# Cross-attention with a mixture of experts: keys projected once and placed by small transfers, value bias added by VectorE

## The chip, the cores and the metric

The kernel runs on one core of a Trainium2 chip (trn2). The metric is the device time of one execution in microseconds (us), the median of the runs shown. Profiles are of one execution each.

## The reference, cut to what matters

`x` is 4 x 1024 x 256 and the context 4 x 154 x 256. One layer of cross-attention (16 heads of 16) and one layer of eight experts, of which each token takes two:

```python
q = (layernorm(x) @ Wq.T + bq)          # heads of 16
k = (ctx @ Wk.T + bk); v = (ctx @ Wv.T + bv)
attn = softmax(q @ k.T / sqrt(16), axis=-1)
x = x + (attn @ v) @ Wo.T + bo
n = layernorm(x)
top_w, top_idx = top_k(softmax(n @ router_w + router_b), 2)
x = x + sum over the two experts e of w_e * gelu(n @ up_e.T) @ down_e.T
```

## The kernel before, in words

The program is written by hand, engine by engine, with semaphores. Each engine runs its own list in order; SP issues most of the transfers. There are three stages.

**Set-up.** SP loads the weights and the context. TensorE projects the keys for eight pairs of heads ("duos"), `keys(j)` at L606 to L615: for each duo a left operand `wk3` of 3 x 32 columns (the duo's 32 key columns three times, which VectorE copied out of `wk_sb` at L1285), two halves of the batch and two halves of the model width, so four fp32 matmuls of 96 x 308 for each of eight duos. A projection in fp32 shows as two records for each matmul. ScalarE takes each duo from PSUM with its bias as f16 (`take_keys`, L905), VectorE makes what f16 lost on the third group of 32 rows (L1274) and writes the duo twice into the packed operand `KP`, masked by `side` so that each head of the duo stands in its own half of the columns (L1278). `unmasked` and the PSUM banks alternate over two duos, so TensorE, ScalarE and VectorE wait for each other. GpSimd fills rows 96 to 127 of `KP` (L539) for the row maxima. Then `values(b)` (L618 to L633) projects the values of each of four batches into PSUM by five groups of two matmuls, each group closed by a matmul of one row of ones with the row of the bias (L631); ScalarE copies six pieces of each batch into `Vt` (L912, L915). The first pair of token tiles goes through layer norm (`ln1_stats` on VectorE, `rstd1` on GpSimd, `ln1_apply` on ScalarE), is turned (`turn_x`, L640) and projected (`project_q`, L649). SP places the packed queries of a pair by twelve small SBUF-to-SBUF transfers, `pack(p)`: eight at L390 for the f16 part, four at L393 for the rest.

**Attention.** 36 steps called `tick(n)` (32 tiles of 128 tokens and a drain). A tick computes the scores of tile n (`scores`, L662, whose row maxima VectorE takes at L1121), the shifted scores and exponentials of tile n-1 (L686, L956), the weighing of the values (L698), the turning and projection of tile n-2, and loads and splits a part of the experts' weights. The first score of tick 0 waits for the queries, `keys_done` and the attention weights; `v_done` is waited for only ahead of tick 1.

**Experts.** 71 blocks of 128 token rows are gathered, multiplied (L858, L872), and added to the output.

The list of SP around the change, as quoted here, sets what goes first:

```python
load_x(1)          # waits for ln1_step, i.e. ln1_apply(0) on ScalarE
pack(0)            # waits for q_hi, the f16 part of the queries
load_x(2)          # waits for ln1_apply(1)
```

and the list of ScalarE ends the set-up with

```python
for b in range(B):
    take_values(b)
ln1_apply(1)
take_xnT(1)
```

Of the kernel before, what the change touches and what calls it, by code (L numbers as in the profile page):

```python
# [110 lines left out]
def bass_xattn_moe(nc, x, ctxT, wqT, bq, wkT, bk, wvT, bv, woT, bo, wr, br, experts, cst_in, sel_in_dram, out):  # L111
    with ExitStack() as ctx:  # L112
# [26 lines left out]
        wk3 = rest[:, 1024:1024 + DC * DUOS * PACK].rearrange("p (c j r n) -> p c j r n", c=DC, j=DUOS, r=3)  # L139
# [9 lines left out]
        bkp = sb("bkp", [PACK, DUOS])  # L149
# [5 lines left out]
        side = sb("side", [P, 2])  # L155
# [23 lines left out]
        unmasked = early[:, 1500:1500 + B * SK].bitcast(F16).rearrange("p (w b k) -> p w b k", w=2, b=B)  # L179
# [65 lines left out]
        k_wide = sem("wk_repeated")  # L245
# [70 lines left out]
        def duo_in_psum(j):  # L316

            return banks[0:PACK, 2 * (j % 2):2 * (j % 2) + 2, 0:DUO].rearrange("p h (b k) -> p h b k", b=2)
# [16 lines left out]
        def _(sp):  # L335
# [14 lines left out]
            load_x(0)  # L350
            sp.dma_start(cst[:], cst_in).then_inc(cst_in_s, 16)
            for r in range(3):
                sp.dma_start(bkp[r * 32:(r + 1) * 32, :].rearrange("p (c a) -> p c a", c=DC),
                             bk.rearrange("(a p) c -> p c a", p=32), allow_slow_non_contiguous=True).then_inc(ctx_in, 16)
# [3 lines left out]
            sp.dma_start(bv_row[:], bv.unsqueeze(0)).then_inc(wv_in, 16)  # L358
            sp.dma_start(wo_sb[:], woT.rearrange("(c p) n -> p c n", p=P)).then_inc(wts_in, 16)
# [52 lines left out]

            load_x(1)
            pack(0)
# [189 lines left out]
        def _(pe):  # L604
            mm = nc.tensor.matmul

            def keys(j):

                if j > 1:
                    pe.wait_ge(k_lo, j - 1)  # L610
                for h in range(2):
                    for c in range(DC):
                        last = mm(banks[0:PACK, 2 * (j % 2) + h, 0:DUO], wk3[:, c, j].rearrange("p r n -> p (r n)"),
                                  ctx_sb[:, c, 2 * h:2 * h + 2, SHIFT:SHIFT + SK], start=c == 0, stop=c == DC - 1)
                last.then_inc(k_ps, 1)  # L615

            def values(b):
# [4 lines left out]
                for rows, at, keys_at, first, step in ((slice(0, P), 0, SHIFT, 0, 2), (slice(0, 32), P, SHIFT + KEY_SECOND, 0, 2),  # L622
# [5 lines left out]
                    for c in range(DC):  # L628
                        mm(o, ctx_sb[:, c, b, keys_at:keys_at + n], wv_sb[:, c, :].rearrange("p (h d) -> p h d", d=HD)[:, pick, :],
                           start=at == 0 and c == 0, stop=False, skip_group_check=True)  # L630
                    last = mm(o, one_row[0:1, 0:n], bv_row[:].rearrange("p (h d) -> p h d", d=HD)[:, pick, :],  # L631
                              start=False, stop=True, skip_group_check=True)
# [169 lines left out]
            pe.wait_ge(k_wide, DC)  # L802
            pe.wait_ge(ctx_in, 80)
            keys(0)
            keys(1)
            pe.wait_ge(cst_in_s, 16)
            turn_x(0)
            keys(2)
            keys(3)
# [3 lines left out]
            for j in range(4, DUOS):  # L813
                keys(j)
            pe.wait_ge(wv_in, 32)
            pe.wait_ge(init_done, 5)
            for f in range(2):
                mm(O[:, f * D:(f + 1) * D], one_row[:], bv_row[:], start=True, stop=True)
            for b in range(B):
                values(b)  # L820
            turn_x(1)
            pe.wait_ge(wts_in, 64)
            pe.wait_ge(keys_done, 2 * DUOS)
# [74 lines left out]
        def _(act):  # L898
            A = nc.scalar.activation

            def take_keys(j):
                act.wait_ge(k_ps, j + 1)
                if j > 1:
                    act.wait_ge(keys_done, 2 * (j - 1))
                A(both_halves(unmasked[0:PACK, j % 2]), duo_in_psum(j), ACT.Identity, bias=bkp[:, j:j + 1]).then_inc(k_hi, 1)  # L905

# [134 lines left out]
            for j in range(4, DUOS):  # L1041
                take_keys(j)
# [48 lines left out]
        def _(dve):  # L1091
# [211 lines left out]
            for j in range(4):  # L1303
                keys(j)
# [163 lines left out]
```

## Time and profile before

| | |
|---|---|
| median of 3 runs | 910.86 us (908.55 to 911.97) |
| time of the profiled execution | 902.86 us |
| its span, first to last instruction | 901.1 us |
| mean granted TensorE clock | 0.95 |
| busy in the span: TensorE | 794.4 us, 88% |
| VectorE, ScalarE, GpSimd | 447.4, 459.5, 524.3 us |
| first score matmul (end of set-up) | at 55.92 us |

The profile is read in stages: set-up to 55.9 us, attention to about 440, routing to 500, experts to the end. All times of rows are us from the start of the span. In rows, PE is TensorE's matmul, PEld its weight load, DVE VectorE, ACT ScalarE, POOL GpSimd and SPq the issuing of a transfer on SP. The granted clock has two levels, 1.00 (2.4 GHz) and 0.50 (1.2 GHz).

### The profile page before, as it was taken

What the parts mean: (1) busy time and instruction counts of PE and PEld (TensorE: products, weight loads), DVE (VectorE), ACT (ScalarE), POOL (GpSimd) and SP (SyncE); (2) the same over time, 40 slices, a digit from 0 to 9 for tenths busy, and PEclk for the clock granted to TensorE, in tenths of its full rate; (3) what the DMA queues carried; (4) which work ended last, traced back from release to release, by engine and by line L of the source; (5) the groups of instructions that cost most, each with busy time, mean ns of one, the idle gap of its engine ahead of it and who ended that gap; (6) DMA issues with size and microseconds to landing.
All of it is one profiled execution on the core that took longest, in us unless ns stands there. A gap on an engine that the chain in (4) does not pass through costs nothing. (4 is left out here: it accounts for less than half of the span.)

```text
span 901.1 us, 21091 instructions
## 1 busy us (share of the span) xinstructions
PE 794.4 (88%) x6218; PEld 543.6 (60%) x6219; DVE 447.4 (50%) x1237; ACT 459.5 (51%) x829; POOL 524.3 (58%) x691
## 2 busy tenths in 40 slices
PE   4969999999999999998300999999999999999995
PEld 2646666666666666666200566666666666666664
DVE  4534555585558566854350344444444444444442
ACT  2335666666665666655400554555455555555541
POOL 7001655557777777677684255654565565556553
PEclk9987999999999999999555999999999999999998
DMA  4011333333333333233511597999799899999993
GB/s 125 18 30 59 108 100 101 100 95 93 108 103 98 92 96 106 78 92 73 180 47 24 112 147 137 136 145 141 136 132 143 143 143 146 145 139 155 132 145 58
DMA packets 220989, 98.24 MB, mean 109 GB/s; under 512 B 172753, under 2 KB 211922, under 8 KB 220402
## 3 DMA queue, kind: packets, MB, share of 16 engines
q1 hardware_dynamic: 205154, 79.22, 42.4%
q0 software_dynamic: 15760, 18.05, 13.9%
q8 instruction: 43, 0.70, 0.4%
q14 instruction: 32, 0.26, 0.2%
HBM read 36.57 MB, written 18.03 MB: 61 GB/s over the span
## 5 line engine op out<-in xcount | busy, mean ns | idle before, releaser
L858 PE MATMUL banks<-W,lo 128*128 x852 | 198.0, 383 | 5.2 <-issue 4.3
L872 PE MATMUL banks<-W,SX 128*128 x1704 | 198.0, 273 | 1.3 <-DVE lo L1385 1.3
L872 PEld LDWEIGHTS banks<-W,SX 128*128 128x128 f16 x1704 | 166.1, 98 | 36.8 <-issue 3.4
L1378 DVE SCALAR_TENSOR_TENSOR area<-SX,area 128x512 f16<-128x512 f32 x142 | 98.5, 694 | 166.6 <-ACT area L1073 166.0
L1121 DVE TENSOR_REDUCE mx<-banks 128x2 f32<-128x308 f32 x256 | 116.0, 471 | 120.6 <-PE banks L662 120.0
L492 POOL TENSOR_TENSOR gate<-gate 128x1 f32<-128x1 f32 x174 | 83.4, 479 | 142.8 <-DMA out_dram<-lo,ids 37.7
L858 PEld LDWEIGHTS banks<-W,lo 128*128 128x128 f16 x852 | 83.8, 98 | 93.7 <-issue 11.6
L698 PE MATMUL banks<-SX,W 128*34 128x128 f32 x1536 | 130.0, 280 | 8.3 <-DVE attn L1143 4.6
L1069 ACT ACTIVATE SX<-banks 128x512 f32<-128x512 f32 x142 | 84.9, 598 | 72.3 <-PE banks L858 70.6
L698 PEld LDWEIGHTS banks<-SX,W 128*34 128x34 f32 x1536 | 87.3, 112 | 41.6 <-issue 24.1
L956 ACT ACTIVATE SX<-banks 128x512 f32<-128x512 f32 x160 | 91.6, 594 | 27.5 <-PE banks L686 25.9
L580 POOL DMA_INDIRECT out_dram<-lo,ids x54 | 86.5, 1601 | 32.1 <-issue 29.8
L1061 ACT ACTIVATE lo<-banks 128x256 f16<-128x256 f32 x71 | 27.2, 384 | 145.8 <-PE banks L846 145.8
L1073 ACT ACTIVATE area<-SX 128x512 f16<-128x512 f32 x142 | 89.4, 630 | 6.2
L686 PE MATMUL banks<-area,W 128*128 128x128 f16 (+1 forms) x768 | 84.0, 231 | 0.8 <-ACT area L971 0.8
L570 POOL DMA_INDIRECT hi<-n_dram,idg x71 | 73.4, 1033 | 11.2 <-issue 10.0
L524 POOL DMA_INDIRECT list_dram<-ent,pos x64 | 68.4, 1068 | 14.8 <-issue 14.4
L662 PE MATMUL banks<-W,area 96*128 96x308 f16 x256 | 72.6, 305 | 3.8 <-DVE mx L1121 3.0
L686 PEld LDWEIGHTS banks<-area,W 128*128 128x128 f16 (+1 forms) x768 | 50.0, 101 | 39.0 <-issue 10.1
L846 PE MATMUL banks<-cst,hi 128*128 128x128 f32 x142 | 27.8, 278 | 46.6 <-DMA hi<-n_dram,idg 44.3
L531 POOL TENSOR_SCALAR hi<-hi 128x512 f32<-128x512 f32 x24 | 36.1, 1503 | 46.9 <-ACT W L994 46.7
L531 POOL TENSOR_SCALAR lo<-lo 128x512 f32<-128x512 f32 x24 | 36.0, 1502 | 30.2 <-ACT W L994 30.0
(139 smaller groups left out, 991.3 us busy)
## 6 DMA issues: line engine op xcount, KB each, us to landing
area<-area SPq DMA_DIRECT2D x192, 32.0 KB
hi<-experts_dram SPq DMA_DIRECT2D x24, 256.0 KB, 3.2
lo<-experts_dram SPq DMA_DIRECT2D x24, 256.0 KB, 3.7
xt<-x_dram SPq DMA_DIRECT2D x16, 256.0 KB, 2.9
xr<-x_dram SPq DMA_DIRECT2D x32, 128.0 KB, 2.7
out_dram<-x SPq DMA_DIRECT2D x32, 128.0 KB, 2.4
n_dram<-n SPq DMA_DIRECT2D x32, 128.0 KB, 2.2
SX<-experts_dram SPq DMA_DIRECT2D x3, 1024.0 KB, 7.8
```

What stands on the lines that cost most here:

```text
L492: G.tensor_tensor(gate[:, 1:2], gate[:, 0:1], gate[:, 0:1], ALU.add).then_inc(gate_step, 1)
L570: pool.indirect_dma_start(out=xg[:, j, :], out_offset=None, in_=n2_dram, in_offset=bass.IndirectOffsetOnAxis(ap=idg[:, j, :], axis=0)).the ...
L580: pool.indirect_dma_start(out=out_rows, out_offset=bass.IndirectOffsetOnAxis(ap=ids[:, j, :], axis=0), in_=y[j], in_offset=None, bounds_ch ...
L686: last = mm(ST[turn % 2][row:row + n, c * P:(c + 1) * P], KP[:, k // BATCH_TILES, 2 * quad + s, key:key + n], QP[p % 2][:, 2 * quad + s, p ...
L698: last = mm(O[s * SIDE:s * SIDE + 2 * VH, quad * P:(quad + 1) * P], Vt[:, k // BATCH_TILES, quad, s, kind].rearrange("p s v -> p (s v)"), ...
L858: last = mm(UP[par][u], xgT[:, par, xa, c, :], W16[:, bass.ds(v + (at + wa * PIECE), PIECE)], start=c == 0 and n == 0, stop=c == DC - 1 an ...
L872: last = mm(Y[:, 0:D], hT[slot][:, k // 4, ha, k % 4], W16[:, bass.ds(v + (at + wa * PIECE), D)], start=k == 0 and n == 0, stop=k == F // ...
L956: A(SX[:, k % 2, g * 4 * P:(g + 1) * 4 * P], ST[turn % 2], ACT.Exp, scale=HD ** -0.5).then_inc(exp_done, 1)
L1069: A(hh[:, par, of], UP[par][u], ACT.Gelu, scale=1 / (X_SCALE * W_SCALE)).then_inc(gelu_done, 1)
L1073: A(hN[slot][:, u, 0], hh[:, par, of], ACT.Copy, scale=H_SCALE).then_inc(h_hi, 1)
L1121: V.tensor_reduce(mx[:, 2 * j:2 * j + 2], SC[j % 2][:, 0:DUO].rearrange("p (h k) -> p h k", k=SK), AX.X, ALU.max).then_inc(s_max, 1)
L1378: V.scalar_tensor_tensor(hN[slot][:, u, 1], hh[:, par, u * 512:(u + 1) * 512], H_SCALE, hN[slot][:, u, 0], ALU.mult, ALU.subtract).then_in ...
```

## The change

What it does, by engine. **TensorE**: the keys are projected once, from `wk_sb` itself, as two column blocks of 128 x 308 in four banks (8 matmuls where there were 32). The matmuls that added the value bias are gone; the order becomes keys, turn, clear of the bank O, values of batch 0, queries, values of batches 1 to 3. **ScalarE**: takes two key blocks in place of eight duos, with `ln1_apply(0)` between them, and no values. **VectorE**: clears `KP`, takes the rest of two key blocks (L1258), and takes the values from PSUM with the bias added (`take_values`, L1267 and L1270), after the statistics of the second pair; the copies of the key weights, the masks `side` and the sixteen masked writes are gone. **SP**: three loads of the key bias by 4-byte elements become one of 128 x 2; a broadcast load of the value bias is new; and 24 small transfers (`pack_keys`, L417), each of 16 rows by 8 runs of 154 f16 numbers (308 bytes a run, 39.4 KB in all), place the keys in `KP` ahead of `pack(0)`.

SP before, from the load of the second pair (`xt`) on; `area` holds the packed queries:

```order
L348 DMA xt<-x_dram 128x2x256 [waits ln1_step]
L390 DMA area<-area 32x2x256 [waits queries_first_part]
L390 DMA area<-area 32x2x256 x7
L393 DMA area<-area 32x2x256 [waits projected_taken]
L393 DMA area<-area 32x2x256 x3
L348 DMA xt<-x_dram 128x2x256 [waits ln1_step]
```

and with the change (`W<-SX` are the keys):

```order
L347 DMA xt<-x_dram 128x2x256 [waits ln1_step]
L417 DMA W<-SX 16x8x154 [waits k_first_part,keys_cleared]
L417 DMA W<-SX 16x8x154 x15
L417 DMA W<-SX 16x8x154 [waits k_second_part]
L417 DMA W<-SX 16x8x154 x7
L388 DMA area<-area 32x2x256 [waits queries_first_part]
L388 DMA area<-area 32x2x256 x7
L391 DMA area<-area 32x2x256 [waits projected_taken]
L391 DMA area<-area 32x2x256 x3
L347 DMA xt<-x_dram 128x2x256 [waits ln1_step]
```

24 transfers stand between the second load of tokens and the first packing of queries.

VectorE with the change, from its first instruction (W 96x4928 is `KP`, cleared as 4-byte words; cst the constants):

```order
L1273 MEMSET W 96x4928
L1274 MEMSET ones 128x128
L1275 MEMSET cnt 128x8
L1277 TENSOR_SCALAR head_of<-cst 128x16 [waits constants_loaded]
```

The clearing stands ahead of all else on VectorE; before, the list began with the two small clearings.

ScalarE with the change, from its first instruction to the second pair of tiles:

```order
L907 ACT_TABLE_LOAD [waits k_in_psum]
L907 ACTIVATE SX<-banks,bk_sb 128x4x154 [waits bk_loaded]
L920 ACTIVATE xn<-xt,sh,rs 128x256 [waits ln1_rstd]
L920 ACTIVATE xn<-xt,sh,rs 128x256
L907 ACTIVATE SX<-banks,bk_sb 128x4x154 [waits k_in_psum]
L913 ACTIVATE xnT<-banks 128x512 [waits turned_in_psum]
L937 ACTIVATE area<-banks,bq_sb 128x256 [waits projected_in_psum,wq_loaded]
L937 ACTIVATE area<-banks,bq_sb 128x256
L920 ACTIVATE xn<-xt,sh,rs 128x256 [waits turned_in_psum,ln1_rstd]
```

The second pair's layer norm (the last row) stood behind all keys and all values; now it stands right behind the first pair's queries. The diff, cut to its core:

```diff
--- before.py
+++ after.py
@@ -136,7 +136,7 @@
-        wk3 = rest[:, 1024:1024 + DC * DUOS * PACK].rearrange("p (c j r n) -> p c j r n", c=DC, j=DUOS, r=3)
+        bv_bc = rest[:, 1024:1024 + D]
@@ -146,13 +146,12 @@
-        bkp = sb("bkp", [PACK, DUOS])
+        bk_sb = sb("bk_sb", [P, DC])
...
-        side = sb("side", [P, 2])
@@ -176,7 +175,7 @@
-        unmasked = early[:, 1500:1500 + B * SK].bitcast(F16).rearrange("p (w b k) -> p w b k", w=2, b=B)
+        kh, kl = (early[:, 1500 + s * B * SK:1500 + (s + 1) * B * SK].bitcast(F16).rearrange("p (b f k) -> p b f k", b=B, f=DC) for s in range(2))
@@ -313,9 +312,9 @@
-        def duo_in_psum(j):
...
-            return banks[0:PACK, 2 * (j % 2):2 * (j % 2) + 2, 0:DUO].rearrange("p h (b k) -> p h b k", b=2)
+        def keys_in_psum(f):
...
+            return banks[:, 2 * f:2 * f + 2, 0:DUO].rearrange("p h (b k) -> p h b k", b=2)
@@ -348,14 +347,13 @@
             load_x(0)
+            sp.dma_start(bk_sb[:], bk).then_inc(bk_in, 16)
...
-            for r in range(3):
-                sp.dma_start(bkp[r * 32:(r + 1) * 32, :].rearrange("p (c a) -> p c a", c=DC),
-                             bk.rearrange("(a p) c -> p c a", p=32), allow_slow_non_contiguous=True).then_inc(ctx_in, 16)
...
+            sp.dma_start(bv_bc, bv.unsqueeze(0).broadcast_to([P, D])).then_inc(wv_in, 16)
@@ -410,7 +408,21 @@
+            def pack_keys(part, places):
+                to = KP.rearrange("p b (f a) (s k) -> p (b f) a s k", f=DC, s=2)
+                for a in range(4):
+                    for s in range(2):
+                        for r in places:
+                            rows = r * 32 + s * HD
+                            sp.dma_start(to[rows:rows + HD, :, a, s, :],
+                                         part[a * 32 + s * HD:a * 32 + (s + 1) * HD].rearrange("p b f k -> p (b f) k")).then_inc(keys_done, 16)
...
+            sp.wait_ge(k_clear, 1)
+            sp.wait_ge(k_hi, DC)
+            pack_keys(kh, (0, 1))
+            sp.wait_ge(k_lo, DC)
+            pack_keys(kl, (2,))
@@ -604,14 +616,11 @@
-            def keys(j):
...
-                if j > 1:
-                    pe.wait_ge(k_lo, j - 1)
+            def keys(f):
...
-                        last = mm(banks[0:PACK, 2 * (j % 2) + h, 0:DUO], wk3[:, c, j].rearrange("p r n -> p (r n)"),
-                                  ctx_sb[:, c, 2 * h:2 * h + 2, SHIFT:SHIFT + SK], start=c == 0, stop=c == DC - 1)
+                        last = mm(banks[:, 2 * f + h, 0:DUO], wk_sb[:, c, f * P:(f + 1) * P], ctx_sb[:, c, 2 * h:2 * h + 2, SHIFT:SHIFT + SK],
+                                  start=c == 0, stop=c == DC - 1)
@@ -626,10 +635,8 @@
                     for c in range(DC):
-                        mm(o, ctx_sb[:, c, b, keys_at:keys_at + n], wv_sb[:, c, :].rearrange("p (h d) -> p h d", d=HD)[:, pick, :],
-                           start=at == 0 and c == 0, stop=False, skip_group_check=True)
-                    last = mm(o, one_row[0:1, 0:n], bv_row[:].rearrange("p (h d) -> p h d", d=HD)[:, pick, :],
-                              start=False, stop=True, skip_group_check=True)
+                        last = mm(o, ctx_sb[:, c, b, keys_at:keys_at + n], wv_sb[:, c, :].rearrange("p (h d) -> p h d", d=HD)[:, pick, :],
+                           start=at == 0 and c == 0, stop=c == DC - 1, skip_group_check=True)
...
             def turn_x(p):
@@ -799,28 +806,25 @@
-            pe.wait_ge(k_wide, DC)
-            pe.wait_ge(ctx_in, 80)
-            keys(0)
-            keys(1)
+            pe.wait_ge(wk_in, 16)
+            pe.wait_ge(ctx_in, 32)
+            for f in range(DC):
+                keys(f)
...
             turn_x(0)
-            keys(2)
-            keys(3)
+            pe.wait_ge(wv_in, 48)
+            pe.wait_ge(init_done, 5)
+            for f in range(2):
+                mm(O[:, f * D:(f + 1) * D], one_row[:], bv_row[:], start=True, stop=True)
+            values(0)
...
-            for j in range(4, DUOS):
-                keys(j)
-            pe.wait_ge(wv_in, 32)
-            pe.wait_ge(init_done, 5)
-            for f in range(2):
-                mm(O[:, f * D:(f + 1) * D], one_row[:], bv_row[:], start=True, stop=True)
-            for b in range(B):
+            for b in range(1, B):
                 values(b)
             turn_x(1)
...
-            pe.wait_ge(keys_done, 2 * DUOS)
+            pe.wait_ge(keys_done, 16 * 24)
...
             for n in range(TICKS + 2):
@@ -898,22 +902,9 @@
         def _(act):
...
-            def take_keys(j):
-                act.wait_ge(k_ps, j + 1)
-                if j > 1:
-                    act.wait_ge(keys_done, 2 * (j - 1))
-                A(both_halves(unmasked[0:PACK, j % 2]), duo_in_psum(j), ACT.Identity, bias=bkp[:, j:j + 1]).then_inc(k_hi, 1)
...
-            def take_values(b):
-                act.wait_ge(v_ps, b + 1)
-                v = v_columns(b)
-                for rows, at, c, s in ((slice(0, LIVE), 0, 0, 0), (slice(0, 32), P, 1, 0),
-                                       (slice(32, 64), 2 * P, 1, 1), (slice(64, LIVE), 2 * P, 1, 1)):
-                    A(Vt[rows, b, :, :, c, s, 0:HD], v[rows, at:at + P].rearrange("p (q i d) -> p q i d", q=QUADS, i=2),
-                      ACT.Copy).then_inc(v_done, 1)
-                for i, rows in enumerate((slice(0, HALF_KEYS), slice(HALF_KEYS, P))):
-                    A(Vt[rows, b, :, i, 2, 1, 0:HD], v[rows, 3 * P:3 * P + QUADS * HD].rearrange("p (q d) -> p q d", q=QUADS),
-                      ACT.Copy).then_inc(v_done, 1)
+            def take_keys(f):
+                act.wait_ge(k_ps, f + 1)
+                A(both_halves(kh[:, :, f]), keys_in_psum(f), ACT.Identity, bias=bk_sb[:, f:f + 1]).then_inc(k_hi, 1)
...
             def take_xnT(p):
@@ -1029,20 +1020,13 @@
-            act.wait_ge(ctx_in, 80)
+            act.wait_ge(bk_in, 16)
             take_keys(0)
+            ln1_apply(0)
...
-            ln1_apply(0)
...
-            take_keys(2)
-            take_keys(3)
...
             take_q(0)
-            for j in range(4, DUOS):
-                take_keys(j)
-            act.wait_ge(v_zero, 7)
-            for b in range(B):
-                take_values(b)
@@ -1269,29 +1253,30 @@
-            def keys(j):
-                dve.wait_ge(k_hi, j + 1)
-                V.scalar_tensor_tensor(both_halves(unmasked[64:PACK, j % 2]), duo_in_psum(j)[64:PACK], bkp[64:PACK, j:j + 1],
-                                       both_halves(unmasked[64:PACK, j % 2]), ALU.add, ALU.subtract).then_inc(k_lo, 1)
-                dve.wait_ge(k_lo, j + 1)
-                for s in range(2):
-                    V.tensor_scalar(KP[0:PACK, :, j, s * SK:(s + 1) * SK], unmasked[0:PACK, j % 2], side[0:PACK, s:s + 1], None,
-                                    ALU.mult).then_inc(keys_done, 1)
...
+            def keys_rest(f):
+                dve.wait_ge(k_hi, f + 1)
+                V.scalar_tensor_tensor(both_halves(kl[:, :, f]), keys_in_psum(f), bk_sb[:, f:f + 1], both_halves(kh[:, :, f]),
+                                       ALU.add, ALU.subtract).then_inc(k_lo, 1)
...
+            def take_values(b):
+                dve.wait_ge(v_ps, b + 1)
+                v = v_columns(b)
+                bias = bv_bc.rearrange("p (q i s d) -> p q i s d", q=QUADS, i=2, s=2)
+                for rows, at, c, s in ((slice(0, LIVE), 0, 0, 0), (slice(0, 32), P, 1, 0),
+                                       (slice(32, 64), 2 * P, 1, 1), (slice(64, LIVE), 2 * P, 1, 1)):
+                    V.tensor_tensor(Vt[rows, b, :, :, c, s, 0:HD], v[rows, at:at + P].rearrange("p (q i d) -> p q i d", q=QUADS, i=2),
+                                    bias[rows, :, :, s], ALU.add).then_inc(v_done, 1)
+                for i, rows in enumerate((slice(0, HALF_KEYS), slice(HALF_KEYS, P))):
+                    V.tensor_tensor(Vt[rows, b, :, i, 2, 1, 0:HD], v[rows, 3 * P:3 * P + QUADS * HD].rearrange("p (q d) -> p q d", q=QUADS),
+                                    bias[rows, :, i, 1], ALU.add).then_inc(v_done, 1)
...
+            V.memset(KP[0:PACK], 0.0).then_inc(k_clear, 1)
...
-            dve.wait_ge(wk_in, 16)
-            for c in range(DC):
-                V.tensor_copy(wk3[:, c], wk_sb[:, c, :].rearrange("p (j n) -> p j n", j=DUOS).unsqueeze(2).broadcast_to([P, DUOS, 3, 32])).then_inc(k_wide, 1)
...
-            same = cst[:, C_HM:C_HM + H // DC].rearrange("p (a s) -> p s a", s=2)
...
-            V.tensor_reduce(side[:], same, AX.X, ALU.add).then_inc(set_step, 1)
-            dve.wait_ge(set_step, 3)
-            V.tensor_scalar(side[:], side[:], -HD ** 0.5, None, ALU.mult).then_inc(set_step, 1)
             V.tensor_copy(ident16[:], ident)
@@ -1299,16 +1284,18 @@
             ln1_aggr(0)
-            dve.wait_ge(set_step, 4)
-            for j in range(4):
-                keys(j)
+            dve.wait_ge(bk_in, 16)
+            for f in range(DC):
+                keys_rest(f)
...
-            for j in range(4, DUOS):
-                keys(j)
...
             ln1_aggr(1)
+            dve.wait_ge(wv_in, 48)
+            dve.wait_ge(v_zero, 7)
+            for b in range(B):
+                take_values(b)
...
             for n in range(TICKS + 2):
...
```

## Rows read from the trace of the kernel before

**Rows 1.** Busy time by stage (windows): each engine, TensorE's granted clock, DMA share, GB/s.

```profile
52.70:55.40 2.70, 0.00 (x0) 0.00 (x0) 0.00 (x0) 2.51 (x8) 0.00 (x0) 1.00 0.00 0
55.90:66.40 10.50, 6.23 (x21) 3.26 (x19) 6.89 (x19) 2.45 (x4) 2.08 (x5) 0.67 0.20 58
66.40:78.50 12.10, 12.10 (x85) 7.13 (x85) 3.43 (x10) 5.58 (x10) 0.00 (x0) 0.58 0.38 115
78.50:89.80 11.30, 11.07 (x100) 7.49 (x100) 7.33 (x24) 6.04 (x12) 4.24 (x7) 1.00 0.01 1
...
100.00:200.00 100.00, 97.36 (x914) 68.38 (x913) 65.62 (x207) 63.56 (x119) 56.89 (x82) 1.00 0.34 104
```

**Rows 2.** TensorE in order of time, set-up: start, length, instructions, idle before.

```profile
9.12 7.36 PE L613 MATMUL banks<-SX,W 128*96 128x308 f32 x16 [9.12 <-DMA bkp<-bk_dram]
...
24.45 1.89 PE L649 MATMUL banks<-xnT,wq_sb 128*128 128x256 f32 x8
...
34.57 1.13 PE L818 MATMUL banks<-bv_row,one_row 1*128 1x256 f32 x4
35.62 0.71 PE L629 MATMUL banks<-W,SX 128*128 128x128 f32 x4
...
52.38 0.32 PE L631 MATMUL banks<-bv_row,one_row 1*64 1x64 f32 x2
55.42 0.66 PE L640 MATMUL banks<-cst,xn 128*128 128x128 f32 x4 [2.73 <-ACT xn L929]
55.92 0.50 PE L662 MATMUL banks<-W,area 96*128 96x308 f16 x2
```

**Rows 3.** ScalarE in order of time, set-up.

```profile
13.60 1.28 ACT L905 ACT_TABLE_LOAD   x1 [13.60 <-PE banks L613]
14.90 0.77 ACT L905 ACTIVATE SX<-banks,bkp 96x616 f16<-96x616 f32 x1
...
52.73 1.03 ACT L912 ACTIVATE W<-banks 122x128 f32<-122x128 f32 x4 [2.73 <-PE banks L631]
...
54.28 1.09 ACT L929 ACTIVATE xn<-xt,sh,rs 128x256 f32<-128x256 f32 x2
```

**Rows 4.** Issue of transfers on SP in order of time, set-up.

```profile
1.41 1.36 SPq L341 DMA_DIRECT2D SX<-ctxT_dram  x2
...
27.30 5.13 SPq L390 DMA_DIRECT2D area<-area  x8
32.48 3.15 SPq L393 DMA_DIRECT2D area<-area  x4
55.40 0.38 SPq L348 DMA_DIRECT2D xt<-x_dram  x1
```

**Rows 5.** Transfers of the first 62 us: KB each, median us from issue to landing.

```profile
SX<-ctxT_dram SPq DMA_DIRECT2D x2, 308.0 KB, 4.5
```

**Rows 6.** Issue time of one transfer (source lines L341, L353, L348): ns min/median/max.

```profile
L341 SPq DMA_DIRECT2D SX<-ctxT_dram x2: 615/661/707, 1.4 to 2.2; - x2
L353 SPq DMA_DIRECT2D bkp<-bk_dram x3: 612/613/682, 4.0 to 5.4; - x3
L348 SPq DMA_DIRECT2D xt<-x_dram x13: 374/452/621, 2.8 to 278.8; - x13
```

**Rows 7.** All GB/s moved from 27 to 37 us in 40 slices (transfers), and a window behind the last packing transfer.

```profile
GB/s 0 0 0 0 0 0 76 56 0 127 4 51 80 0 121 10 33 99 0 109 23 16 115 0 94 37 74 113 2 63 66 10 0 0 51 80 0 119 12 0
...
36.50:37.00 0.50, 0.50 (x5) 0.38 (x5) 0.50 (x3) 0.00 (x0) 0.00 (x0) 1.00 0.03 6
```

**Rows 8.** VectorE and GpSimd, set-up: clearings, constants, layer norm, queries' rest.

```profile
0.93 0.17 DVE L1281 MEMSET ones<- 128x128 bf16 x1 [0.93 <-PEq L1462]
1.04 0.07 DVE L1282 MEMSET cnt<- 128x8 f32 x1
...
8.45 0.17 DVE L1289 TENSOR_SCALAR head_of<-cst 128x16 f32<-128x16 f32 x1 [3.49 <-DMA cst<-cst_dram]
...
11.72 0.51 POOL L501 TENSOR_SCALAR sh<-mv,rs 128x1 f32<-128x1 f32 x2
```

More of the change, by code:

```diff
@@ L244, in bass_xattn_moe @@
         set_step = sem("masks_made")
-        k_wide = sem("wk_repeated")
+        k_clear, bk_in = sem("keys_cleared"), sem("bk_loaded")
         k_ps, k_hi, k_lo = sem("k_in_psum"), sem("k_first_part"), sem("k_second_part")
```

## The prediction

> **What bounds the kernel now.** I read the table of busy time by stage first. Between 100 and 200 us TensorE is busy 97.36 of 100 us at clock 1.00 [rows 1], so attention runs at TensorE's pace, and whatever starts it earlier should end it earlier. The set-up is another stage: it ends at the first score matmul, at 55.92 us [rows 2]. So the question is what is late there, and I read each engine's list in order of time.
>
> TensorE first [rows 2]. It starts at 9.12, released by the key bias. The reader is to see long blocks with hardly a gap: keys from 9.12 to 34.6 with the first tokens' turn and queries between, then a clear of a bank, then values with their bias rows from 35.62 to 52.70 (17.1 us). After that it idles 2.73 us and is released by ScalarE, L929. ScalarE's list says why: its layer norm of the second pair stands behind the last values, which it takes from 52.73 on, and runs at 54.28 [rows 3]. SP had issued the queries' packing by 35.63 [rows 4]. So the set-up ends by TensorE's own work plus the tail of ScalarE; SP and its transfers are 19 us early.
>
> **The change, part by part.** The profiled execution took 902.86 us with a span of 901.1; the median of the runs is 910.86, 8.0 above it. I make the sum against the profiled execution and carry the difference over to the median.
>
> *Start of the keys.* The wait for the 4-byte bias loads and for VectorE's copies goes; next is the context. Its second load is issued at about 2.1 (two in 1.36 us from 1.41 [rows 4]) and lands 4.5 later [rows 5]: start at 6.7, not 9.12.
>
> *Keys on TensorE.* 8 matmuls of 308 columns are 16 records. The first 16 records now take 7.36 us [rows 2]; the left operand's 128 columns in place of 96 change nothing in the columns streamed. ScalarE started at 13.60, 4.48 after TensorE [rows 3], when the first 8 were done. So block 0 is ready at 11.2, block 1 at 14.1. The other 48 records go.
>
> *ScalarE to the second block.* Table load and first take end 2.07 after the start (13.60 to 15.67 [rows 3]): 13.3. Layer norm of pair 0 takes 1.09 as pair 1's does [rows 3]: 14.4; GpSimd has its scale by 12.23 [rows 8], and one more 0.5 us of issue ahead of the constants leaves it in time. The second take, 0.77, ends at 15.2.
>
> *SP, the new long part.* The load of pair 1 goes at 14.4 and takes up to 0.62 [rows 6], so the first key transfer is issued at 15.3. A transfer of this kind has no row: 16 rows by 8 runs of 308 bytes, 128 pieces, 39.4 KB. The nearest is the queries' packing, 32 rows by 2 runs of 512 bytes, 64 pieces, 32.8 KB: eight from 27.30 to 32.48, 0.648 each [rows 4]. From below, the shortest issue of any kind is 0.374 plus a gap of 0.045, 0.42; from above on the side of issue, the context loads with 512 pieces each take up to 0.71 [rows 6]; what the transfer itself could cost is in the rivals. I take 0.648, because form and place (SBUF to SBUF, one queue) are the same: 24 x 0.648 = 15.6, to 30.9. Behind it on SP stand the queries' twelve, 8.33 us (27.30 to 35.63 [rows 4]), to 39.2. The last packing traffic is over by 36.9, 1.3 after the last issue [rows 7]: 40.5.
>
> *What lies beside it, at nothing.* TensorE: turn 0.7, clear 1.1, queries 1.9 [rows 2], values 11.4 (80 of the 120 records of 17.1 us stay [rows 2]), so 15 us behind keys done at 14.1, in part beside waits for VectorE. VectorE takes the values behind the statistics of pair 1, from about 24: 24 small instructions, of which ScalarE's four took 1.03 [rows 3], say 0.3 each, 7 us. TensorE, ScalarE and VectorE are done near 31. The bias matmuls, the largest thing removed after the keys, are thus worth nothing more, since SP covers them to 40.5; were that cover gone, the end would be 31. VectorE's clearing of 4928 words: (165 - 65) ns over 120 elements from the two small clearings is 0.83 ns each [rows 8], 4.1 us, from 0.93 to about 5.2. VectorE then waits for the constants until 8.45 anyway. If it cost double, 8.2 us, layer norm would slip some 1 us and stay inside ScalarE's wait for the keys. The load of tokens for pair 2 stands behind the packing: issued 39.2, ahead of the first score by 1.3, where now it is ahead by 0.52; no loss.
>
> *End of set-up.* 40.5 in place of 55.92: -15.4.
>
> *Tick 0.* It takes 10.5 us now at a mean clock of 0.67 with TensorE busy 6.23 [rows 1]. TensorE will have been idle for 9 us ahead of it, not 2.7, so I expect it at 0.50 throughout: 6.23 x (0.67/0.50 - 1) is 2.1 us of slower work, of which most lies beside VectorE's maxima. Bounds 0 and 2.1; I take 0.5, since VectorE is busy 6.89 there and paces it.
>
> Sum: -15.4 + 0.5 = **-14.9**: 888.0 for a profiled execution like this one, 896.0 against the median.
>
> **A rule weighed.** The packing row shows transfers of 32.8 KB leaving one queue 0.648 apart though the last needs 1.3 us behind its issue: they overlap [rows 4, 7]. The Trainium skill (DMA: Bandwidth & Descriptors, Anatomy of one DMA) fits one DMA of the software-generated kind as about 2.0 us plus its bytes at 436 KB a microsecond. Paid one by one, which the page does not say of SP's queue, that would be an estimated 2.09 each and 50 us for the keys, some 34 us more than my 15.6, a slower kernel (rival D); the 0.648 of the rows speaks against paying it that way.
>
> **The rivals.**
>
> A. *Half the rows, half the rate.* A key transfer touches 16 rows where a packing one touches 32. In quarter-microsecond slices the packing peaks at 94 to 127 GB/s [rows 7]. At half of that, 47 to 63, 39.4 KB need 0.62 to 0.84 us. At 0.84 the transfer and not the issue sets the pace: 24 x 0.19 = 4.6 more, gain 10.3, 900.6. For it: the rows of one transfer are few. Against: the stretches between the peaks are empty. The Trainium skill (SBUF — State Buffer, Door 1: The DMA port swizzle) says that bandwidth goes by the ports that the rows reach; 16 rows reach half as many as 32, an estimated 109 GB/s and 0.36 us, which would stay hidden.
>
> B. *Price by pieces.* If the 0.648 is the price of 64 pieces, 128 cost 1.30: 31.1 us, end of set-up at 55.9, no gain: 910.9. Against: the context's 512 pieces were issued in 0.71 [rows 6].
>
> C. *The clock.* After 9 us of idleness the clock may stay at 0.50 a tick longer than now. The tick of 66.40 to 78.50 at 0.58 was busy 12.10 for 85 records, the next at 1.00 11.07 for 100 [rows 1]: 142 against 111 ns, so 3.1 us over 100 records; were all its work doubled, it would be 11.1. I take 5, nearer the row. Gain 9.9, 901.0. Against: the low stretch ended inside the first dense tick before, too.
>
> D. *Slower: one after the other.* If a key transfer is not started before the one ahead has landed, each costs about 1.9 (0.60 of issue and 1.3 to landing [rows 4, 7]). 24 x 1.9 = 45.6, SP at 60.9, queries at 69.2, first score at 70.5: +14.6, with tick 0's 0.5 some 926. It makes the kernel slower by over 0.5% from 1.46 us a transfer on (the first score at 55.9 + 4.6 - 0.5 = 60.0; (60.0 - 1.3 - 8.3 - 15.3) / 24). Against: the packing rows, and no rule of order among the 24; for it only that all write into one tile.
>
> **How the numbers follow.** Forecast 0.72, A 0.10, C 0.08, B 0.06, D 0.04. About 0.5% (4.6 us) is what a measurement of this kernel can tell from no change. Faster by more: forecast, A and C, 0.90; same: B, 0.06; slower: D, 0.04. Predicted 896. The range: down to 889, issue at 0.42 (5.5 less) and no loss in tick 0, with a run's spread of 2; up to 904, which holds A and C with 3 for spread. B and D stay outside.
>
> **What would show it.** First key matmul near 6.7; 16 key records; 24 issues at L417 at 0.6 to 0.7 from about 15.3 to 31; ScalarE, VectorE and TensorE idle from about 31; first score near 40.5, released by the queries' transfers; attention ticks of 11.3 as now. Wrong would be: issues over 0.8 or traffic without gaps (A, B, D), a clock of 0.50 for over a tick of dense work (C), or a first score that waits for an engine other than SP.

## The result, and the profile after

The changed kernel takes 886.33 us (median of 4, 882.89 to 887.73), beside 909.7 (4 runs, 906.97 to 911.97) of the kernel before on the same chip: a ratio of 0.9739, 95% interval 0.9698 to 0.9779, or 23.4 us less. Faster was right. The time lies 2.7 us below the range (889 to 904) and 9.7 below the 896.0 predicted. Here and below, medians are of all executions, and ratios of those within 1.5% of the fastest of their kernel. The two profiled executions differ by less: 887.73 and 902.86, by 15.1, close to the 14.9 of the sum. So the set-up has to be checked step by step, and the further 8 us looked for elsewhere.

SP's list of the changed kernel, in order of time (start, length, what), answers to [rows 4]:

```profile
13.74 0.38 SPq L347 DMA_DIRECT2D xt<-x_dram  x1
14.46 16.41 SPq L417 DMA_DIRECT2D W<-SX  x24
30.92 5.07 SPq L388 DMA_DIRECT2D area<-area  x8
36.03 2.51 SPq L391 DMA_DIRECT2D area<-area  x4
38.59 0.59 SPq L347 DMA_DIRECT2D xt<-x_dram  x1
```

One transfer's issue time and its time to landing (source line L417):

```profile
L417 SPq DMA_DIRECT2D W<-SX x24: 599/602/1407, 14.5 to 30.3; - x24
DMA to landing us min/median/max: 2.1/2.2/3.0
```

SP issues without a pause from 14.46 to 38.54. Twenty-three of the 24 key transfers are issued in 0.60 to 0.74 us, the price of a packing transfer; a single one of 1.41 us makes 16.41 of the forecast 15.6. Each lands 2.2 us after its issue while the next goes 0.65 behind it, so they overlap.

TensorE, ScalarE and VectorE of the changed kernel in order of time, answering to [rows 2, 3, 8]:

```profile
6.76 5.89 PE L622 MATMUL banks<-SX,W 128*128 128x308 f32 x16 [6.76 <-DMA SX<-ctxT_dram]
24.14 7.20 PE L638 MATMUL banks<-W,SX 128*128 128x128 f32 x40 [2.46 <-DVE W L1270]
31.27 0.66 PE L647 MATMUL banks<-cst,xn 128*128 128x128 f32 x4
39.94 0.67 PE L669 MATMUL banks<-W,area 96*128 96x308 f16 x2 [8.02 <-DMA area<-area]
```

```profile
10.67 1.28 ACT L907 ACT_TABLE_LOAD   x1 [10.67 <-PE banks L622]
13.62 0.76 ACT L907 ACTIVATE SX<-banks,bk_sb 128x616 f16<-128x616 f32 x1
31.96 0.60 ACT L913 ACTIVATE xnT<-banks 128x512 f32<-128x512 f32 x1 [6.53 <-PE banks L647]
```

```profile
1.92 4.17 DVE L1273 MEMSET W<- 96x4928 uint32 x1 [1.92 <-issue]
7.99 0.17 DVE L1277 TENSOR_SCALAR head_of<-cst 128x16 f32<-128x16 f32 x1 [1.75 <-DMA cst<-cst_dram]
32.55 0.47 DVE L1270 TENSOR_TENSOR W<-banks,W 64x64 f32<-64x64 f32 x2
```

All three are done by 33.0. TensorE then idles 8.02 us, and its releaser is the queries' packing: SP holds the path. The stages behind it, by windows, answering to [rows 1] (busy time of TensorE, its weight loads, VectorE, ScalarE and GpSimd with their instructions, then TensorE's clock, the DMA share and GB/s):

```profile
39.90:50.30 10.40, 6.33 (x19) 3.58 (x19) 6.91 (x19) 1.85 (x3) 2.07 (x5) 0.66 0.19 58
50.30:61.20 10.90, 10.88 (x85) 6.45 (x85) 3.46 (x10) 5.59 (x10) 0.00 (x0) 0.67 0.44 127
61.20:72.50 11.30, 11.07 (x101) 7.51 (x101) 7.34 (x24) 6.03 (x12) 4.23 (x7) 1.00 0.00 0
100.00:200.00 100.00, 97.19 (x917) 68.37 (x915) 65.68 (x206) 65.40 (x122) 60.14 (x85) 1.00 0.34 101
```

The first dense tick, the first in which TensorE works all the time, takes 10.9 us at a mean clock of 0.67, where it took 12.1 at 0.58 [rows 1]; dense attention is as before. The end of that tick (the first weighed values) moves from 78.50 to 61.18, 17.3 us earlier. Three ticks of this execution, from 309, 332 and 357 us, took 0.7, 1.2 and 1.6 us more than in the kernel before, so the last tile is only 13.4 earlier. The stages behind it add 1.7 to the 15.1 by which the two executions differ.

### The profile page after: what moved, and what is told of

Same layout as the page of the kernel before. It is cut to its first block, busy times and chain, and to the rows that moved or that the text cites. A ratio compares the mean times of both kernels' runs of the same rounds, so it can differ in the third digit from the quotient of the medians.

```text
span 885.9 us, 20902 instructions
## 1 busy us (share of the span) xinstructions
PE 770.6 (87%) x6130; PEld 531.5 (60%) x6131; DVE 442.5 (50%) x1236; ACT 449.1 (51%) x799; POOL 522.7 (59%) x691
## 4 chain that ended last, share of the span: by engine, by line
PE 32%; DMA 11%; POOL 4%; issue 3%; DVE 1%; POOLq 1%; SPq 0%; ACT 0%; DVEq 0%
PE banks L862 15%; PE banks L876 15%; DMA out_dram<-lo,ids 5%; DMA out_dram<-hi,ids 2%; POOL list_dram L536 2%; DMA hi<-n_dram,idg 1%; PE banks L850 1%; POOL gate L504 1%; DMA list_dram<-ent,pos 1%; DMA SX<-area 1%; DMA lst<-list_dram 0%; SPq L454 0%; DVE lo L1372 0%; DVE hi L1372 0%; POOLq L112 0%
## 5 line engine op out<-in xcount | busy, mean ns | idle before, releaser
L1045 ACT ACTIVATE lo<-banks 128x256 f16<-128x256 f32 x71 | 27.2, 383 | 147.0 <-PE banks L850 147.0
L543 POOL TENSOR_SCALAR lo<-lo 128x512 f32<-128x512 f32 x24 | 36.0, 1501 | 32.0 <-ACT W L985 31.9
```

## The experiments

Each kernel was timed against the kernel before on the same chip, in five batches. The chips differ from batch to batch, so ratios are compared, and medians only inside a batch.

### Repeats

> The kernel before, run again for a second profile. The medians fell by 23.4 us, the two profiled executions by 15.2, and the first score by 16.0. Theory 1 (the profiled execution of before was some 7 us quicker than its kernel usually is, behind the set-up): first score again at 55.9 within 0.3 us, time 905 to 912, and the excess over 902.9 in attention or in the experts' stage. Theory 2 (the executions differ in the set-up): first score at 60 or later.

> The changed kernel, run again. Both theories: 883 to 888, ratio 0.974 to the kernel before, first score at 39.9 within 0.3 us. Read for where its executions differ from each other, by the starts of the ticks and of the blocks.

Two unchanged copies of before gave 906.0 (ratio 1.0021, 0.9992 to 1.0051) and 904.05 (0.9998, 0.9946 to 1.005), with the first score at 55.52 and 55.68: the set-up of the first profile is repeated. The changed kernel gave 881.48 beside 903.5, 0.9777 (0.974 to 0.9813), 22.0 us less. The gain is over 20 us on a second chip as well. Its first score came at 41.33 and not within 0.3 of 39.9: the context landed later, the first key matmul began at 7.53 instead of 6.76, and from the first key transfer on the two profiles run alike (25.5 us to the first score in both). The end of the first dense tick was at 76.70 and 78.3 in the two copies of before and at 61.68 here, so the set-up with its first two ticks gives 15 to 17 us, whichever execution one takes.

### One part alone

Keys as changed, values as before (cut; TensorE's queries also stand ahead of all the values again, and the broadcast load of the value bias is gone):

```diff
+                    last = mm(o, one_row[0:1, 0:n], bv_row..., start=False, stop=True)   # bias row stays
-            for b in range(B): take_values(b)     # VectorE
+            for b in range(B): take_values(b)     # ScalarE, ahead of ln1_apply(1)
```

> The keys' part alone: keys projected once and placed by 24 transfers; the values keep their bias matmuls and ScalarE takes them ahead of the second pair's layer norm. By the prediction's sum SP covers the values: TensorE has keys to 12.7, turn, queries (3.2 us) and values with bias (17.1), so about 36, then ScalarE's tail of 3 us and the turn: first score at 40.0, the same as with the whole change, total within 2 us of it. Rival (the values' part carries much of the gain): 5 us or more above the whole change.

Values as changed, keys as before, on the kernel before, whose order on TensorE stays:

> The values' part alone on the kernel before: bias added by VectorE, ScalarE freed, keys in eight duos. TensorE's values shrink from 17.1 to about 11 us if VectorE does not hold them up, and ScalarE's tail of 2.7 us goes: first score 8 to 9 us earlier (47), time 901. Rival (VectorE is late, as it holds the keys' masked writes until 36.9 and takes values at 1.6 us a batch): values spaced by 2.6 us anyway, no hold-up, same number; if it does hold up, first score at 50 or later.

Keys alone: 880.55, ratio 0.9791 (0.9739 to 0.9844), the whole gain, though four executions stood at 880 and two at 890. Values alone: 887.34, ratio 0.9821 (0.9788 to 0.9854); the first dense tick ends at 63.3. TensorE's first score in both, keys alone first:

```profile
40.24 0.67 PE L670 MATMUL banks<-W,area 96*128 96x308 f16 x2 [0.78 <-DMA area<-area]
44.53 0.43 PE L662 MATMUL banks<-W,area 96*128 96x308 f16 x2
```

So the keys alone take 15.7 us out of the set-up and the values alone 11.4, and the two don't add: with both in, SP's list is the longer path. With the keys alone it is the longer one by 0.78 only. The values' forecast was a miss: 47 and 901 were expected, 8 to 9 us of gain, and the time fell by 16.2. Their 80 records took 8.97 us where some 11 were expected. The two times are not of the set-up alone either: keys alone has the tiles where the whole change puts them, values alone where the kernel before has them (see below).

### The price of a key transfer

```diff
+                            sp.dma_start(unused[rows:rows + HD, a, :]..., part[...]).then_inc(keys_twice, 16)
```

Behind each key transfer stands a second of the same form, into columns that nothing reads.

> The changed kernel with each key transfer issued a second time, into rows that nothing reads (24 transfers more, same form), waited for with the keys. Theory (issue on SP, 0.65 us each, sets the end of the set-up, and the stages behind follow one for one): first score 15.6 us later, at 55.5; total 897, or as far under the kernel before as the part behind the set-up gives, 6 to 8. Rival (the transfers' own time counts, not the issue): first score at 60 or later.

```profile
22.24 0.60 SPq L419 DMA_DIRECT2D W<-SX  x1
22.88 0.61 SPq L421 DMA_DIRECT2D W<-SX  x1
23.53 0.61 SPq L419 DMA_DIRECT2D W<-SX  x1
```

```profile
57.30 0.67 PE L673 MATMUL banks<-W,area 96*128 96x308 f16 x2 [25.40 <-DMA area<-area]
```

The list of SP, and TensorE's first score: 0.645 from issue to issue, and the first score at 57.30, 16.0 us later than the 41.33 of the repeat. Counted from each kernel's first key transfer it is 41.7 us against 25.5, 16.2 more. That is 0.67 for each of 24 transfers, all of it on the path. The first score missed the expected 55.5: the list began 1.2 us later than in the first profile of the changed kernel, and one issue took 1.73. The time is 900.02 (0.9957, 0.9923 to 0.9992), where 897 was expected. Its first score is 1.4 later than the 55.92 of the kernel before, its first dense tick ends at 78.2 beside 78.5, and still it is the faster one by 0.4%: something behind that tick is faster with the change.

### Two queues

ScalarE issues half of the 24: four behind `take_xnT(0)`, eight behind `ln1_apply(1)`. The lines are joined here, and the waits of ScalarE left out:

```diff
-            pack_keys(kh, (0, 1)); sp.wait_ge(k_lo, DC); pack_keys(kl, (2,))
+            pack_keys(sp, kh, (0,), range(4)); pack_keys(sp, kh, (1,), range(2))
+            pack_keys(act, kh, (1,), range(2, 4))     # ScalarE, behind take_xnT(0)
+            pack_keys(act, kl, (2,), range(4))        # ScalarE, behind ln1_apply(1)
```

> The changed kernel with half of the 24 key transfers issued by ScalarE: four behind xnT of pair 0, eight behind the layer norm of pair 1; SP keeps twelve. Theory (SP's list is what sets the end of the set-up): SP's twelve end at 22.5, the queries' at 30.2, landed by 31.5; ScalarE's eight end at about 31; first score at 32 to 33, 7 to 8 us earlier. TensorE then idles 1 us and not 8 ahead of tick 0, so the clock may also stay at 1.00 longer: total 7 to 11 us under the changed kernel, 871 to 875. Rival (transfers of two queues hold each other up): first score no earlier than 37.

SP and TensorE of this kernel, in order of time:

```profile
15.04 7.87 SPq L328 DMA_DIRECT2D W<-SX  x12
22.96 5.88 SPq L397 DMA_DIRECT2D area<-area  x8
28.89 2.53 SPq L400 DMA_DIRECT2D area<-area  x4
```

```profile
32.98 0.42 PE L668 MATMUL banks<-W,area 96*128 96x308 f16 x2 [1.67 <-DMA area<-area]
```

The first score comes at 32.98, 8.3 earlier than in the repeat, of which 7.5 lie behind the first key transfer, and TensorE waits 1.67 instead of 7.72. The time is 876.82, ratio 0.971 (0.9659 to 0.976), the lowest of all, though not the 871 to 875 expected. The first dense tick ends 10.5 earlier (51.2), the last tile 6.7 and the profiled execution only 4.7: ticks 13, 15 and 27 (of 0 to 31) took 1.6, 0.8 and 1.8 us more. Its interval overlaps that of the repeat (from 0.974) by a hair.

### Where the rest comes from: 32 bytes

With the whole set-up accounted for, 5 to 8 us were open. Dropping `side`, a tile of 8 bytes, moves every later tile 32 bytes down in SBUF; among them is `area`, which in the experts' stage holds the hidden rows that SP's transposing transfers read. Before, `area` starts 32 bytes past a multiple of 512; after, on one. An unused tile of 8 bytes undoes that:

```diff
+        shift = sb("shift", [P, 2])
         head_of = sb("head_of", [P, H])
```

> The changed kernel with the same unused tile, so that these tiles stand 32 bytes over a multiple of 64, as in the kernel before. Theory 3: 887 to 890, 6 to 8 above the changed kernel, first score at 39.9. Rival: within 2 us of the changed kernel, 881 to 883.

> The kernel before with one unused 8-byte tile ahead of head_of, so that head_of and all tiles behind it (xt, area, SX, hi, lo, lst) stand 32 bytes higher: at multiples of 64 bytes in place of 32 over one. That is also where the change puts them modulo 64, since it drops side. Theory 3 (what the change gains behind the set-up, 6 to 8 us in the medians, comes of this shift: the experts' stage has the hardware queue at 60 to 62% of the transfer engines in the layouts of before and 56 to 57% with the change): 895 to 899, 6 to 8 below the kernel before, set-up unchanged with the first score at 55.9, queue share near 56%. Rival (chance from run to run, or something else of the change): within 2 us of the kernel before.

The changed kernel with the tile: 891.18, 0.9867 (0.9817 to 0.9917), first score at 40.71, between the 39.94 and 41.33 without. Its set-up is untouched and 40% of the gain is gone. The kernel before with it, 64 bytes past a multiple of 512: 904.26, 0.9992 (0.9954 to 1.0031), nothing. The kernel before with `side` allocated last, so that the later tiles stand exactly where the change puts them:

> The kernel before with the 8-byte tile side allocated last, so that head_of and every tile behind it stand at exactly the addresses that they have in the changed kernel, 32 bytes lower (area, SX, hi and lo at multiples of 512 bytes). No instruction is added or taken. Theory 3, refined after 32 bytes up did nothing to the kernel before and cost the changed one 9.7 us (512-byte places are good, 32 and 64 over are not): first score at 55.9, total 895 to 898, 7 to 10 below the kernel before, hardware queue under 58% in the experts' stage. Rival (the layout only matters together with something else in the change): 903 to 906.

902.21, 0.9943 (0.9906 to 0.9981): 5.2 us of gain by the ratio without any of the change, less than the 7 to 10 expected. Then the changed kernel with all later tiles 512 bytes up, with `area` alone 32 bytes off, and with `SX` (where the transposed rows arrive) alone off:

> The changed kernel with an unused tile of 512 bytes ahead of head_of: all later tiles 512 bytes higher, area, SX, hi and lo again at multiples of 512. Theory (place modulo 512 or a divisor counts): 880 to 883, as the changed kernel. Rival (any move from these addresses costs, or the extra tile itself does): 889 to 893.

> The changed kernel with area alone 32 bytes over a multiple of 512 (it is the source of the hidden rows' transposing transfers); SX, hi, lo and the rest move by 512 bytes and keep their place modulo 512. If the reading side of these transfers is what the place matters for: 888 to 892. If not: 880 to 883.

> The changed kernel with SX alone 32 bytes over a multiple of 512 (it is the destination of the transposing transfers); area stays, hi, lo and the rest move by 512 bytes. If the writing side counts: 888 to 892. If not: 880 to 883. Should neither this nor the run with area move the time, it is hi, lo or the small tiles.

| in one batch, on one chip | median us | executions | ratio to before |
|---|---|---|---|
| all 512 up | 883.30 | 879.2 to 888.4 | 0.9746 |
| `SX` alone 32 off | 883.12 | 879.5 to 889.1 | 0.9749 |
| `area` alone 32 off | 892.13 | 887.7 to 898.7 | 0.9848 |

It is `area`. How its place costs time is less clear. GpSimd's waits for the output's transfers between 510 and 870 us (us in total, times, longest), first with `area` 32 off, then with all 512 up:

```profile
POOL gate L506 <- DMA out_dram<-lo,ids: 48.1, 29, 3.3
POOL gate L506 <- DMA out_dram<-hi,ids: 26.0, 14, 2.4
```

```profile
POOL gate L505 <- DMA out_dram<-lo,ids: 18.5, 12, 3.1
POOL gate L505 <- DMA out_dram<-hi,ids: 8.7, 5, 2.4
```

74.1 us in 43 waits against 27.2 in 17: the transfer is more often what comes last there. In all GpSimd waits hardly longer: with its waits at that line for VectorE it is 108.4 against 103.9. The transposes themselves, in the same two kernels (issue in ns, min/median/max):

```profile
L464 SPq DMA_TRANSPOSE SX<-area x126: 1232/1328/3490, 512.9 to 857.6; - x126
```

```profile
L463 SPq DMA_TRANSPOSE SX<-area x129: 1232/1301/2683, 509.1 to 858.7; - x129
```

From the first turn of gathered tokens to the end of the span, the six profiled executions with `area` 32 off take 407.5 to 415.4 us (mean 411.8), the ten with it on a multiple of 512 (of either kernel or of parts of the change) 402.1 to 407.5 (mean 404.7): 7.1 us.

How coarse the grid is:

> The changed kernel with area 64 bytes over a multiple of 512, all else at its place modulo 512. If 64 bytes are the unit that counts: 880 to 884 and 256-byte packets at a mean of 23 ns in the experts' stage. If the unit is larger: 888 to 893 and 24.5 to 25.5 ns.

> An unused tile of 64 bytes stands ahead of head_of in the changed kernel, so that every later tile lies 64 bytes higher and area at the very address that it has in before_shift, which gained nothing. If a second tile (hi, lo or one of attention's) suffers at 64 bytes past 512, this one should lose 4 to 9 us as well: a ratio of 0.985 to 0.989, near 890. If before_shift was only an unlucky measurement, or the stage behaves so in the kernel before alone, it should come out as the changed kernel: 0.974 to 0.980, near 882.

> area and SX stand where the changed kernel has them; hi, lo and every tile behind them lie 64 bytes higher. If hi or lo at 64 bytes past 512 is what cost before_shift its gain, this shows the same loss as after_64 (ratio 0.985 to 0.989). If it is a tile ahead of area, or none, it comes out near 0.977.

`area` alone 64 off: 883.28, ratio 0.9806 (0.9752 to 0.986); 256 off: 882.3, 0.9789 (0.9732 to 0.9845). Neither loses what 32 does. All later tiles 64 up, as in before_shift: 886.86, 0.9801 (0.9735 to 0.9866), but three executions at 880 to 884 and three at 890 to 895. Only those behind `SX` 64 up: 881.78, 0.977 (0.9732 to 0.9808). So `hi` and `lo` at 64 cost no time that shows.

The transfers tell another grid than the times. SP's hardware queue from 510 to 860 us (packets, MB, share of the 16 transfer engines), with `area` alone 32, 64 and 256 off, then with all 512 up:

```profile
q1 hardware_dynamic: 141354, 33.02, 59.4%
q1 hardware_dynamic: 144166, 33.76, 60.4%
q1 hardware_dynamic: 144096, 33.76, 56.1%
q1 hardware_dynamic: 143799, 33.77, 56.1%
```

A packet of 256 bytes takes 24.9, 24.8, 23.0 and 23.0 ns there on average. Over all profiles it is 22.7 to 23.7 with `area`, `hi` and `lo` on a multiple of 512 or `area` 256 past one, 24.6 to 25.3 with `area` 32 past, and 24.4 to 25.5 with it 64 past (24.3 with `hi` and `lo` alone 64 past). So a place 64 off slows the packets as 32 off does: before_shift, at 62.2% and 25.5 ns, had not left the slow places, which fits its missing gain. Yet the stage with `area` 64 past takes 405.5 and 406.5 us in two kernels with the change and 408.0 in before_shift, between the two groups above. Slower packets go with every loss, but why 64 off costs the changed kernel little or nothing and 32 off 7 us stays open.

### A second group of executions

The two odd times of keys alone called for a repeat of that kernel.

> The keys' part alone, again, for a profile in either mode. It has two groups of times, four at 879 to 881 and two at 890. Theory 4 (now and then the clock is taken down to 0.50 while the values run with their one-row bias matmuls, so that TensorE is 10 us late; SP's list ends at 40 and hides nothing of that): again about a third of the times some 10 us above the others; if the profile is one of the late ones, values at 0.50 and first score near 50, otherwise values at 1.00 and first score at 40. Rival (the second group is of the experts' stage): a late profile has its first score at 40.

880.4, 0.9773 (0.9711 to 0.9836). Over both batches eight executions stand at 877.5 to 880.8, four at 887.9 to 890.2 and none between. Its profiled execution was one of the late ones, with the first score at 49.88, so the rival is out; that of the first batch was an early one. The same window while the values are projected, early, then late:

```profile
24.00:32.00 8.00, 8.00 (x59) 5.82 (x57) 0.00 (x0) 2.44 (x11) 0.00 (x0) 1.00 0.37 58
```

```profile
24.00:32.00 8.00, 8.00 (x34) 5.68 (x34) 0.00 (x0) 1.83 (x8) 0.00 (x0) 0.50 0.37 56
```

TensorE is busy the whole window in both and had worked without a gap since 15.6, yet its clock is 1.00 in one and 0.50 in the other, with 59 and 34 records. The first dense tick ends at 60.9 and 71.9. The kernel before does it too. Its copy with `side` last was caught late; below it and the repeat of before in the same window:

```profile
40.00:48.00 8.00, 8.00 (x36) 5.63 (x34) 0.00 (x0) 1.43 (x6) 0.00 (x0) 0.50 0.00 0
```

```profile
40.00:48.00 8.00, 8.00 (x59) 5.70 (x58) 0.00 (x0) 2.50 (x11) 0.00 (x0) 1.00 0.00 0
```

Its first score was at 66.80 instead of 55.52.

The mean clock of each execution tells how often this happens, as far as two late profiles (0.938 and 0.936) and the early ones of these kernels (0.950 to 0.955) can vouch for it. Of 84 executions of before in the five batches, 23 have a mean clock of 0.935 to 0.940 and a median of 913.9 us, 61 have 0.945 or more and a median of 903.9; there is none between. The share differs: 3 of 17 in the first batch, 9 of 17 in the fourth. The third copy of before, expected in two groups (896 to 909, and above 911 one time in five or six), had three of 12 at 0.937 or 0.938 and 911.0 to 914.4. Without such executions before_low stands at 899.2 beside 906.3, 7.1 less, which is what the stage gives. The whole change does not depend on it where it was seen: with all tiles 512 up the clock was 0.50 from 23.8 to 44.3, and the first score came at 39.79 all the same, because SP sets it. What decides the clock was not found.

## Why the prediction was right, and where it went wrong

**The bound.** Right: set-up was a chain of its own, and what starts attention earlier ends it earlier, but for the 0 to 6 us that ticks lost again in some executions.

**Start and keys.** 6.76 for 6.7. The 16 records took 5.89, not 7.36. No wait makes the difference: the records start 0.51 us apart at first and 0.26 later, as TensorE's clock rises from one level to the other, and 11 of them went at the slow pace in the kernel before, 5 here and 8 in the repeat, whose row took 6.74. So one row was no fixed price, and block 0 was ready at 10.67 for 11.2 here and 12.06 in the repeat.

**ScalarE.** Second take done at 14.38 for 15.2, by the earlier keys alone.

**SP.** First key transfer 14.46 for 15.3, last done 30.87 for 30.9, queries done 38.54 for 39.2. The choice of 0.648 from the packing row held (0.645); that the last came on time is luck, a start 0.8 early and one issue 0.8 too long. Rivals A, B and D are dead: neither half the rows nor twice the pieces changed the issue, and the transfers overlap. Each lands 2.2 us after its issue, near the 2.09 that I had estimated from the Trainium skill (DMA: Bandwidth & Descriptors, Anatomy of one DMA), whose figure is for transfers of the software-generated kind; but it is paid once, behind the last, not 24 times.

**Others at nothing.** Right while SP is the path: TensorE done at 31.9, VectorE at 33.0, against "near 31", and the clearing 4.17 for 4.1, though from 1.92 and not 0.93. With half of the key transfers moved off SP, the first score came at 32.98 as that cover ended.

**End of set-up.** 39.94 for 40.5.

**Tick 0.** Wrong by a little: 10.4 us at clock 0.66, no 0.5 lost; and the first dense tick gained 1.2 where I expected nothing. Rival C went the other way. Up to the end of that tick the change gives 17.3 in the first pair of profiles and 15.0 in the repeats; I had 14.9.

**The step that failed** is "I make the sum against the profiled execution and carry the difference over to the median", with what it takes for granted: that nothing behind tick 0 changes. The stages behind stand in the sum at nothing, and no reason is given. The sum is 8.5 short of 23.4. First, the experts' stage runs some 7 us faster (9 in the one batch that moved `area` alone, 5 in before_low by the ratio), since the removal of `side` puts `area` on a multiple of 512 bytes. I had read the diff for instructions and not for addresses. Second, the set-up with its first two ticks gives up to 2.4 more than summed. Third, the late executions of before, which cost it 10 us each and the changed kernel nothing in the one seen, raise its median by their share, from one in six to one in two in the batches; what they are worth in the 4 executions of the result, where only the profiled one has its clock on record, stays open. Against these stand up to 4 us that ticks lost again. That the two profiles differ by 15.1, as forecast, was chance: before's was 6.8 under its median, after's 1.4 over, and the experts' stage of this pair differs by 2.5 only.

The range was also a little narrower than its own terms: 896.0 less 5.5, 0.5 and 2 is 888, not 889. The 886.33 lies below either.

## What to carry to other kernels

A removed or added tile moves every later one: before a change is costed, compare the addresses of buffers that transfers read in a transfer-bound stage, and in an experiment hold them fixed. Many small transfers from one queue cost their issue, some 0.65 us each here; when that is the longest list, divide it over a second queue whose engine idles. And a pair of profiles is one draw from each kernel: where a step's price matters, take two of each.

## What was not expected of the hardware

- A source of transposing transfers 32 bytes past a multiple of 512 cost the 71 blocks 7 to 9 us. At 32 and at 64 past, the 256-byte packets took 24.4 to 25.5 ns on average instead of 22.7 to 23.7; at 256 past they did not, and at 64 past the changed kernel lost no time that shows (883.28 beside 882.3 at 256).
- TensorE's clock went to 0.50 in the middle of gapless work, as two profiles show; by their times it did so in 4 of 12 executions of one kernel, and by mean clock in 23 of 84 of another. The fp32 projection then has 34 records in 8 us instead of 59.
- One of 24 issues took 1.41 us (in another kernel 1.73), one of the 17th to 20th in every kernel that issues them from SP alone, the others 0.60 to 0.74.
